# Rows of biases spread by TensorE, and the first norm's work shared by groups, in a fused layernorm, expert and attention kernel

**Profile.** The page is one execution under the profiler, slowest core; times in us unless marked ns, Lnnn a source line. Parts: engine busy times, 40 slices in busy tenths (PEclk is TensorE's granted clock), DMA queues, the critical chain, the costliest instruction groups (busy, mean ns, idle before and its releaser), DMA issues.

```text
span 214.1 us, 3740 instructions
## 1 busy us (share of the span) xinstructions
PE 157.0 (73%) x1063; PEld 126.5 (59%) x1063; DVE 119.4 (56%) x613; ACT 73.2 (34%) x231; POOL 94.2 (44%) x115
## 2 busy tenths in 40 slices
PE   0008999999969898667999974204869999999910
PEld 0003449999968782234778752102329999999910
DVE  1798912534447430356898898898303646556520
ACT  2019005353425220046756662311015353433400
POOL 8050077777300002788841303777700355463750
PEclk9999999999999999999999997555899999999995
DMA  4999615959897641111129701122488999888000
GB/s 120 305 363 303 199 32 190 366 133 376 162 387 273 248 158 34 53 37 37 37 80 317 205 0 37 39 100 100 177 277 255 312 335 300 295 305 304 3 5 0
DMA packets 28133, 38.86 MB, mean 181 GB/s; under 512 B 3381, under 2 KB 21722, under 8 KB 28113
## 3 DMA queue, kind: packets, MB, share of 16 engines
q1 hardware_dynamic: 23248, 31.83, 44.1%
q0 software_dynamic: 2752, 5.74, 9.6%
q10 hardware_dynamic: 2112, 1.05, 1.6%
HBM read 12.06 MB, written 9.25 MB: 100 GB/s over the span
## 4 chain that ended last, share of the span: by engine, by line
PE 45%; DVE 18%; DMA 11%; POOL 11%; issue 6%; SPq 3%; ACT 1%; POOLq 1%
PE bank L578 16%; PE bank L589 15%; POOL yin L361 5%; DMA spare<-blocks 3%; PE bank L528 3%; DVE norm L733 2%; DMA rows<-in_L_attn_x 2%; POOL rs L347 2%; PE bank L560 2%; POOL sorted L372 2%; DMA sorted<-rows,pos 2%; PE bank L638 2%; DMA stage<-blocks 1%; DVE stats L727 1%; PE bank L629 1%
## 5 line engine op out<-in xcount | busy, mean ns | idle before, releaser
L381 POOL DMA_INDIRECT out<-ybuf,xin x23 | 22.6, 983 | 30.3 <-DVE ybuf L1078 25.7
L528 PE MATMUL bank<-ident 128*128 128x512 f32 x52 | 28.1, 688 | 5.3 <-DMA yin<-sorted,pos 3.1
L441 ACT ACTIVATE xt<-bank 128x128 f32<-128x128 f32 x46 | 13.0, 286 | 54.9 <-PE bank L560 53.3
L354 POOL DMA_INDIRECT xin<-y,source x23 | 22.2, 966 | 20.4 <-DVE source L996 13.7
L361 POOL DMA_INDIRECT yin<-sorted,pos x16 | 16.5, 1030 | 31.4 <-DMA sorted<-ybuf 27.6
L539 PE MATMUL bank<-onehot,ones 128*128 128x128 bf16 (+3 forms) x4 | 0.9, 220 | 29.6 <-DVE onehot L814 29.6
L528 PEld LDWEIGHTS bank<-ident 128*128 128x128 f32 x52 | 10.9, 222 | 19.4 <-issue 11.6
L418 ACT ACTIVATE rows<-rows,shift,rstd 128x128 f32<-128x128 f32 x32 | 12.7, 480 | 26.9 <-DVE shift L768 26.9
L372 POOL DMA_INDIRECT sorted<-rows,pos x16 | 15.7, 978 | 13.5 <-DVE pos L869 9.1
L1062 DVE TENSOR_SCALAR hid<-bank,blocks 128x128 f32<-128x128 f32 x32 | 9.0, 345 | 20.7 <-PE bank L578 20.7
L578 PE MATMUL bank<-xt,stage 128*128 128x128 f32 x144 | 19.2, 276 | 1.3 <-DMA stage<-blocks 0.9
(11 more groups left out here) (174 smaller groups left out, 319.9 us busy)
## 6 DMA issues: line engine op xcount, KB each, us to landing
stage<-blocks SPq DMA_DIRECT2D x18, 578.0 KB, 3.9
spare<-blocks SPq DMA_DIRECT2D x12, 578.0 KB, 4.3
sorted<-empty_row SPq DMA_DIRECT2D x1, 2990.0 KB, 13.2
xin<-sorted SPq DMA_DIRECT2D x23, 130.0 KB, 3.3
blocks<-in_L_ffn_W SPq DMA_DIRECT2D x4, 512.0 KB, 7.9
blocks<-in_L_ffn_W SPq DMA_DIRECT2D x8, 256.0 KB, 8.1
sorted<-ybuf SPq DMA_DIRECT2D x23, 64.0 KB, 3.0
rows<-in_L_attn_x SPq DMA_DIRECT2D x4, 256.0 KB, 3.8
```

The costliest lines, as they stand in the source:

```text
L354: G.indirect_dma_start(xin[:, t % XIN, 0:D], None, y_d, bass.IndirectOffsetOnAxis(ap=source[:, t:t + 1].bitcast(U32), axis=0)).then_inc(xi ...
L381: G.indirect_dma_start(out_d.rearrange("b s d -> (b s) d"), bass.IndirectOffsetOnAxis(ap=xin[:, t % XIN, ID:ID + 1].bitcast(U32), axis=0), ...
L441: A.activation(xt[:, t % 3], xt_ps[t % 2], ACT.Copy).then_inc(s["xt_copied"], 1)
L528: MM(bank[3][:].rearrange("p (a n) -> p a n", a=4), ident32[:], ident32[:].rearrange("p (a n) -> p a n", a=1).to_broadcast([P, 4, P]), sta ...
```

**Old kernel.**

| what | value |
|---|---|
| median of 3 runs | 214.47 us |
| the profiled execution | 216.01 us |
| its span | 214.1 us |
| TensorE matmul, busy | 157.0 us (73%) |
| VectorE, busy | 119.4 us (56%) |
| GpSimd, busy | 94.2 us (44%) |
| ScalarE, busy | 73.2 us (34%) |
| chain that ended last, by engine | PE 45%, DVE 18%, DMA 11%, POOL 11% |

**Computes.**

```python
x = L0_attn_x                      # 8 x 256 x 128, float32
x = x + 0.5 * ffn(layernorm(x), wr, br, W1, b1, W2, b2)
x = x + attn(layernorm(x), Wq, bq, Wk, bk, Wv, bv, Wg, bg, Wo, bo)
x = x + 0.5 * ffn(layernorm(x), wr, br, W1, b1, W2, b2)

# ffn: every token goes to one of 8 experts
keys = einsum('btd,d->bt', x, wr) + br
expert_idx = mod(floor(keys).astype(int32), 8)
h = relu(x @ W1[e] + b1[e])        # 128 -> 512
y = h @ W2[e] + b2[e]              # 512 -> 128, kept where expert_idx == e
# attn: linear attention with 16 heads of 8, elu(.)+1 on q and k, a sigmoid gate, output projection
```

**Change tried.** Router weights and their bias now come as one row of 129 numbers, which a matmul with a column of ones spreads over 128 partitions into PSUM; VectorE copies it to SBUF. The second bias of the experts comes as one row of 1024 numbers, and two matmuls spread it. The attention's biases come to 3 partitions instead of 128. For the first norm, variance and power are done for each group of four tiles; the products of group 1 with the router weights are done by GpSimd and summed by ScalarE, and VectorE does the dots of the other three groups. In `route_first` one copy goes, and the work on extra expert blocks moves behind `slot_sources`, or to `bases` in the second layer. SyncE waits for `te_ready` instead of `routed` ahead of the weight copies.

```diff
@@ sync
-                    sp.dma_start(wrb[:], wr_d.rearrange("(a n) -> a n", a=1).to_broadcast([P, D])).then_inc(route_in, 16)
-                    sp.dma_start(brb[:], br_d.to_broadcast([P, 1])).then_inc(route_in, 16)
+                    sp.dma_start(wr_row[0:1, 0:D], wr_d.rearrange("(a n) -> a n", a=1)).then_inc(route_in, 16)
+                    sp.dma_start(wr_row[0:1, D:D + 1], br_d).then_inc(route_in, 16)
...
-                    sp.dma_start(bias_rows[:, i, :], b.rearrange("(a n) -> a n", a=1).to_broadcast([P, D])).then_inc(wa_in, 16)
+                    sp.dma_start(bias_rows[:, i, :], b.rearrange("(a n) -> a n", a=1).to_broadcast([BIAS_PARTS, D])).then_inc(wa_in, 16)
...
-            sp.dma_start(b2raw[:].rearrange("p e d -> p (e d)"),
-                         b2_d.rearrange("(a e) d -> a (e d)", a=1).to_broadcast([P, E * D])).then_inc(b2_in, 16)
+            sp.dma_start(b2raw[:], b2_d.rearrange("(a e) d -> a (e d)", a=1)).then_inc(b2_in, 16)
...
-            sp.wait_ge(routed, 1)
+            sp.wait_ge(te_ready, 1)
@@ gpsimd
+            def products(g):
+
+                pool.wait_ge(x_in[g], 16)
+                pool.wait_ge(wr_ready, 1)
+                G.tensor_tensor(norm[:, group(g), :], xres[:, group(g), :],
+                                wrb.rearrange("p (a n) -> p a n", a=1).to_broadcast([P, GT, D]), ALU.mult
+                                ).then_inc(products_ready, 1)
+
             root(0)
+            products(SHARED)
+            for g in range(1, GROUPS):
+                root(g)
@@ scalar
+            act.wait_ge(products_ready, 1)
+            for j in range(GT * SHARED, GT * SHARED + GT):
+                ins = A.activation(yin[:, j, :], norm[:, j, :], ACT.Identity, accum_out=dots[:, j:j + 1])
+            ins.then_inc(dots_summed, 1)
@@ tensor
             pe.wait_ge(consts_done, 1)
+            pe.wait_ge(route_in, 32)
+            MM(wr_ps, ones32[0:1, :], wr_row[0:1, :], start=True, stop=True).then_inc(wr_spread, 1)
             rank_tokens(0)
             pe.wait_ge(b1_in, 16)
             T(b1_ps, b1raw[:], ident32[0:E * FC, 0:E * FC]).then_inc(b1_turned, 1)
+            pe.wait_ge(b2_in, 16)
+            for i in range(2):
+                ins = MM(b2_ps[i], ones32[0:1, :], b2raw[0:1, i * E * D // 2:(i + 1) * E * D // 2], start=True, stop=True)
+            ins.then_inc(b2_spread, 1)
             fill_wide(4)
             find_sources()
             fill_wide(5)
@@ vector, route_first
                 V.tensor_tensor_scan(scan[:, 0:n], ones32[:, 0:n], r_ps[:, 1, 0:n], 0.0, ALU.mult, ALU.add)
-                V.tensor_copy(tot[:, 0:n], r_ps[:, 1, 0:n])
...
-                V.tensor_tensor(past[p][:], extra_no[:], extra_end[p][:].rearrange("p (a e) -> p a e", a=1).to_broadcast([P, NX, E]),
-                                ALU.is_ge)
...
-                V.tensor_reduce(te_sum[p][:], past[p][:], AX.X, ALU.add)
...
+            def extra_experts(p):
+
+                f = PARTS[p][0]
+                step(V.tensor_tensor(past[p][:], extra_no[:],
+                                     extra_end[p][:].rearrange("p (a e) -> p a e", a=1).to_broadcast([P, NX, E]), ALU.is_ge))
+                ins = V.tensor_reduce(te_sum[p][:], past[p][:], AX.X, ALU.add)
                 if p == 0:
-                    V.tensor_scalar(te[:, f], te_sum[p][:], float(E - 1), None, ALU.min)
+                    step(ins)
+                    V.tensor_scalar(te[:, f], te_sum[p][:], float(E - 1), None, ALU.min).then_inc(te_ready, 1)
+                else:
+                    signal(ins)
@@ vector, the start
             for i in range(GROUPS):
                 dve.wait_ge(x_in[i], 16)
-                ins = tile_stats(0, GT * i, GT)
+                step(tile_stats(0, GT * i, GT))
+                variance(0, GT * i, GT)
+                if i == 1:
+                    dve.wait_ge(wr_spread, 1)
+                    V.tensor_copy(wr_all[:], wr_ps).then_inc(wr_ready, 1)
+            dve.wait_ge(wr_ready, 1)
+            V.tensor_reduce(wrsum[:], wrb, AX.X, ALU.add)
+            for i in range(GROUPS):
+                if i != SHARED:
+                    ins = tile_dots(GT * i, GT)
             step(ins)
-            variance(0, 0, TT)
-            dve.wait_ge(route_in, 32)
-            V.tensor_reduce(wrsum[:], wrb[:], AX.X, ALU.add)
-            step(tile_dots(0, TT))
+            dve.wait_ge(dots_summed, 1)
             raw_key(0)
-            inverse_root(0)
+            inverse_root(0, GROUPS)
```

More of the change, by code:

```diff
@@ L41 @@
 HEAD = 8
+BIAS_PARTS = 3
 EPS = 1e-5
@@ L44 @@
 GT = TT // GROUPS
+SHARED = 1
 ID, ROW, WIDE = D, D + 4, D + 4 + D
@@ L86, in build @@
         w1, w2 = blocks[:, :, W1:W1 + F], blocks[:, :, W2:W2 + F]
-        b1raw, b2raw = sb("b1raw", [E * FC, P]), sb("b2raw", [P, E, D])
+        b1raw, b2raw = sb("b1raw", [E * FC, P]), sb("b2raw", [1, E * D])
         wa = sb("wa", [P, 4, D])
         wo, bgh = sb("wo", [P, D]), sb("bgh", [P, 1])
-        bias_rows, bias_hi, bias_mid = sb("bias_rows", [P, 4, D]), sb("bias_hi", [P, 4, D], BF16), sb("bias_mid", [P, 4, D], BF16)
-        bias_sel, bias_parts = sb("bias_sel", [P, 4, D]), sb("bias_parts", [P, 5, D], BF16)
+        bias_rows, bias_hi, bias_mid = sb("bias_rows", [BIAS_PARTS, 4, D]), sb("bias_hi", [BIAS_PARTS, 4, D], BF16), sb("bias_mid", [BIAS_PARTS, 4, D], BF16)
+        bias_sel, bias_parts = sb("bias_sel", [BIAS_PARTS, 4, D]), sb("bias_parts", [BIAS_PARTS, 5, D], BF16)
         bias_out = bias_parts[:, 3:5, :].rearrange("p a n -> p (a n)")
-        wrb, brb, wrsum = sb("wrb", [P, D]), sb("brb", [P, 1]), sb("wrsum", [P, 1])
+        wr_row, wr_all, wrsum = sb("wr_row", [1, D + 1]), sb("wr_all", [P, D + 1]), sb("wrsum", [P, 1])
+        wrb, brb = wr_all[:, 0:D], wr_all[:, D:D + 1]
         ident32 = sb("ident32", [P, P])
@@ L155, in build @@
         b1_ps = bank[7][:, 0:E * FC]
+        wr_ps = bank[3][:, 0:D + 1]
+        b2_ps = [bank[i][:] for i in (4, 5)]
         source_ps = bank[6][:, 2 * E * TT:2 * E * TT + NT]
@@ L167, in build @@
         NORM1 = [(t, PER_BATCH) for t in range(0, TT, PER_BATCH)]
-        ROOTS = [(0, 0, TT)] + [(1, t, m) for t, m in NORM1] \
+        NORM0 = [(0, t, GT) for t in range(0, TT, GT)]
+        ROOTS = NORM0 + [(1, t, m) for t, m in NORM1] \
             + [(2, 0, HT), (2, HT, TT - PER_BATCH - HT), (2, TT - PER_BATCH, PER_BATCH)]
-        FIRST1, FIRST2 = 1, 1 + len(NORM1)
+        FIRST1, FIRST2 = GROUPS, GROUPS + len(NORM1)
+        RSTD1, RSTD2 = 1, 1 + len(NORM1)
         norm1_of = lambda t: next(g for g, (t0, m) in enumerate(NORM1) if t0 <= t < t0 + m)
@@ L180, in build @@
         y_in = [sem(f"y_in{i}") for i in range(len(NORM1))]
-        route_in, b1_in, b2_in, w_in, wa_in = sem("route_in"), sem("b1_in"), sem("b2_in"), [[sem(f"w{i}_in{k}") for k in range(n)] for i, n in ((1, E // 2), (2, E))], sem("wa_in")
+        route_in, wr_spread, wr_ready, b1_in, b2_in, w_in, wa_in = sem("route_in"), sem("wr_spread"), sem("wr_ready"), sem("b1_in"), sem("b2_in"), [[sem(f"w{i}_in{k}") for k in range(n)] for i, n in ((1, E // 2), (2, E))], sem("wa_in")
         empty_set, filled = sem("empty_set"), sem("filled")
-        rows_out, row_hot_ready, source_done, source_ready = sem("rows_out"), sem("row_hot_ready"), sem("source_done"), sem("source_ready")
+        rows_out, source_done, source_ready = sem("rows_out"), sem("source_done"), sem("source_ready")
+        row_hot_ready = sem("row_hot_ready")
+        products_ready, dots_summed = sem("products_ready"), sem("dots_summed")
         consts_done, dve_step, pool_step = sem("consts_done"), sem("dve_step"), sem("pool_step")
-        b1_turned, bias_ready, wa_ready = sem("b1_turned"), sem("bias_ready"), sem("wa_ready")
+        b1_turned, b2_spread, bias_ready, wa_ready = sem("b1_turned"), sem("b2_spread"), sem("bias_ready"), sem("wa_ready")
         var_ready, pow_ready, rstd_ready = sem("var_ready"), sem("pow_ready"), sem("rstd_ready")
@@ L188, in build @@
         dispatched = [sem(f"dispatched{p}") for p in range(len(PARTS))]
-        onehot_ready, ranked, routed = sem("onehot_ready"), sem("ranked"), sem("routed")
+        onehot_ready, ranked, routed, te_ready = sem("onehot_ready"), sem("ranked"), sem("routed"), sem("te_ready")
         L = [{n: sem(f"f{f}_{n}") for n in ("xt_done", "xt_copied", "h_done", "act_relu", "dve_relu", "y_done", "y_evac", "y_added")}
@@ L466, in attention_rows @@
             def attention_rows(b):
-                act.wait_ge(rstd_ready, FIRST1 + 1 + norm1_of(PER_BATCH * b))
+                act.wait_ge(rstd_ready, RSTD1 + 1 + norm1_of(PER_BATCH * b))
                 for j in range(PER_BATCH * b, PER_BATCH * (b + 1)):
@@ L506, in _ @@
                 if i == HALF_TURN + 1:
-                    act.wait_ge(rstd_ready, FIRST2 + 1)
+                    act.wait_ge(rstd_ready, RSTD2 + 1)
                     rows_normal(1, 0)
@@ L512, in _ @@
             for p, t0, t1 in ((p, t0, t1) for p, (f, t0, t1) in enumerate(PARTS) if p >= 2):
```

(50 more changed lines are left out.)

**Estimate beforehand.** The prediction took the first 27 us, where VectorE's chain feeds TensorE, and the gathers starting there to set everything after. It summed 214.5 - 0.8 (earlier start) - 0.3 (weight-copy wait) to about 213.4 us, range 211.7 to 214.9 us.

**After the run.** Slower: a run takes 3.4% more time than it did.

The changed kernel took 222.89 us, the median of 4 runs (222.22 to 223.81), where the kernel before took 214.87 us beside it (4 runs, 214.06 to 216.02). The ratio is 1.034, with a 95% interval of 1.029 to 1.039: slower by over 3%, where 213.4 us in a range of 211.7 to 214.9 us had been forecast.

What follows compares the result with a forecast made beforehand.

Steps and rivals of the forecast that it cites:

- VectorE would have its one-hot rows about 2.4 us earlier: Routing front: fewer dots, earlier aggregates and work moved off the chain give VectorE its one-hot rows about 2.4 us sooner.
- four dots fewer: First norm and routing on VectorE: four dots fewer, at about 0.22 us a tile, save 0.9 us.
- the shared-out aggregates: First norm on VectorE: aggregates of three groups done while loads still arrive save another 0.9 us.
- the powers in four pieces: First norm: power in four pieces behind GpSimd's products ends close to the last dot, neither helping nor costing much.
- TensorE would not follow: Front: two bias-spreading matmuls add four slow instructions, so TensorE's wide work still ends at 23.2 us, as now.
- twelve instructions: TensorE ahead of the one-hot matmuls: five slow and seven fast, about 7.5 us, from 15.7 to 23.2 us.
- one-hot matmuls that need not keep VectorE's pace: Front: one-hot rows all ready, so their matmuls needn't keep VectorE's 3.66 us for 16; gain 0.5 to 1 us.
- the weight copy that TensorE waits on: TensorE's one wait of 1.8 us on a weight copy: fewer broadcast bytes may shorten it by 0.3 us.
- That start moves the whole rest: After the front: the 0.5 to 1 us gained at the one-hot matmuls carries through everything behind them.
- the change acts in the first 27 us: Opening claim: the change acts only where VectorE's chain feeds TensorE; everything after hangs on the gathers starting there.
- a late bias row: Front, way to a slower result: bias row behind weight loads holds TensorE about 1 us longer, giving 215.3 us.
- A clock that fell: Rival in the narrow-matmul run: other timing of earlier stages lowers the clock; narrow matmuls cost nothing, 214.5 us, turns 4.05 us.

**Why the prediction was wrong.**

The main cause of the loss is one that the forecast of 213.4 us didn't price at all: the attention's bias matmuls read 3 partitions instead of 128. There are four of them in each of the 8 turns, between float32 matmuls that use all 128 rows. With this edit alone, made to the kernel before, the time was 220.82 us, 1.028 of it (1.018 to 1.038), and with the 3 partitions put back to 128 in the changed kernel it fell from 222.89 us to 216.73 us. A steady turn took 4.06 us with 128 rows and 4.95 us with 3. With the edit alone the way from the first turn's q bias (the bias matmul of the queries, one in each turn) to the eighth's took 33.9 us instead of 29.5 us, and that is 4.4 us of the 4.6 us by which that profile's span was longer. The other part of the loss is small: with the 128 rows put back the changed kernel still took 1.007 of the time before, and 0.028 and 0.007 make 0.035, where the full change measured 0.034.

The timelines show where the 0.89 us come from. Before, a bias matmul's weights were loaded while the matmul ahead of it ran; from one key-and-value bias to the next it took 0.54 us. With 3 rows the weight loader stood idle for 0.33 us first, and the step took 0.84 us. There are two such steps in a turn (0.60 us); the output bias and what follows took 0.76 us instead of 0.55 us, and the q bias started 0.09 us later behind the matmul ahead of it. Two more shifts of 0.09 us, behind the q bias and ahead of the first key-and-value bias, go opposite ways. That makes 0.90 us. The load of 3 rows was no longer than one of 128 (91 ns against 99 ns on average); only its place changed. With 64 rows the cost was as with 3 (0.85 us for the step, 222.62 us), with 96 rows as with 128 (0.54 us for the step, 217.97 us).

So the cost doesn't grow as fewer rows are used: 0.85 us for the step with 64, 0.84 us with 3. Nor does it come from the few rows as such. The four float32 instructions that spread the second bias use one row. Where they ran at the fast pace (with the spread behind the one-hot matmuls), the loads of the last two started 0.43 us apart after 0.24 us of idle time, just as the loads of wide matmuls on 128 rows do. Between the last of the four and the first wide matmul behind them, though, the loader stood idle for 1.50 us in the changed kernel, and for 0.52 us when the four used 128 rows too. In these traces the cost stands at the passage between matmuls of 128 rows and those of 1, 3 or 64: with bias matmuls of 3 and of 64 rows the loader stands idle for 0.33 us, almost to the end of the matmul ahead, in front of three of the four in a steady turn, and with those of 96 rows it doesn't (0.3 us in all ahead of the 16 key-and-value bias loads, where 3 rows had 4.2 us). Why such a passage costs this, no run here shows.

The prediction's steps, one by one:

- It said that VectorE would have its one-hot rows about 2.4 us earlier. Right: they start at 20.48 us instead of 22.94 us. The key came 1.8 us earlier, from four dots fewer and the shared-out aggregates; the powers in four pieces ended at 11.25 us, before the last dot.
- It said that TensorE would not follow, as the two matmuls that spread the second bias go ahead of its wide matmuls. Right in kind, but the term was mis-sized: twelve instructions were put at 7.5 us, five slow and seven fast, and took 9.0 us (15.58 to 24.56 us), some eight slow and four fast. The sum had let the spread's four instructions on one row bring the fast pace nearer as wide ones do. With the spread on one row the weight loads of the wide instructions behind it started 0.85 us apart up to 22.84 us. With the biases of attention on 128 partitions, and the spread over 128 rows in the same place, they were 0.43 us apart from 19.92 us on, TensorE came to the one-hot matmuls at 22.92 us, and the first gather started at 25.52 us. With the spread moved behind the one-hot matmuls instead it started at 25.71 us. The times were 214.04 and 213.96 us, 0.994 and 0.993 of the kernel before, where the same kernel without either repair took 216.73 us, 1.007 of it.
- It gave 0.5 to 1 us for one-hot matmuls that need not keep VectorE's pace. They did run closer together, 0.135 us apart instead of 0.22 us, but started 1.25 us later, so the first gather came 0.4 us earlier in the profile of the changed kernel and not at all (27.31 us against 27.36 us) with the attention's biases put back. That is why the kernel without the narrow matmuls had no gain; it still took 1.007 of the time before (1.003 to 1.011). Its profiled execution was 1.3 us longer in span (215.4 against 214.1 us), and one step from q bias to q bias took 6.32 us in it instead of 5.02 us, with a mean granted clock of 0.57 from 98 to 102 us. Whether that is also what makes its median 1.6 us longer stays open.
- It gave 0.3 us for the weight copy that TensorE waits on. The wait went from 1.8 us to 1.6 us.
- "That start moves the whole rest" is the step that failed most, and with it the opening, that the change acts in the first 27 us. It treated all that follows the gathers as unchanged, while the change also touched four matmuls in every turn of attention, where TensorE is busy nearly all the time (29.4 of 30 us with the narrow matmuls alone). That is some 6 of the 9.5 us between forecast and measurement. The start also doesn't move the rest one for one. With the two repairs of the spread, over 128 rows and behind the one-hot matmuls, the first gather came 1.8 and 1.6 us earlier than without, the last matmul of the first expert layer ended 2.3 and 1.6 us earlier (78.14 and 78.82 us instead of 80.46 us), but the first turn's q bias came 0.8 us earlier and 0.15 us later (91.94 and 92.87 us instead of 92.72 us), and from it to the eighth's it took 27.7 and 27.6 us instead of 30.5 us. The granted clock, on average over a stretch, was low at other places: 0.57 and 0.59 from 84 to 92 us instead of 0.79, and 1.00 from 98 to 102 us instead of 0.57. So how much of the gain of these repairs is the earlier gather, and how much is where the clock fell, isn't shown.
- The way to the other side that it named, a late bias row, didn't happen: TensorE began the spread at 15.58 us, right behind the small transpose. By the prediction's own terms that way gave 215.2 us and not 215.3 us (214.5 + 1 - 0.3).

A clock that fell was a rival cause. In the changed kernel's profile the granted clock was 0.50 from 98 to 104 us. TensorE's waits at the first turns don't tell why: they were up to 0.92 us long at a time, and up to 0.90 us in the kernel before, whose clock stayed at 1.00 from 92 to 125 us. The second and third steps from q bias to q bias took 7.58 and 5.85 us where the kernel before had 5.02 and 3.92 us. That profile therefore has 2.7 us in its first turns (4.5 us more in these two steps, less 0.9 us for each) that the steady turns don't explain. But falls came in other kernels too: with the narrow matmuls alone it was 0.72 on average from 86 to 92 us and 1.00 from 97 to 127 us, and with 128 rows in the changed kernel it was 0.81 from 97 to 106 us. The kernel before has mean clocks of 0.912 to 0.942 over its own runs. So the fall isn't needed for the loss; whether the narrow matmuls make it more frequent was not settled.

**What to carry to other kernels.**

Count what stands around a small matmul, not only what it does: here a contraction over 3 rows between matmuls of 128 rows left the weight loader idle for 0.33 us and its load in the open, and with zero rows up to 128 the kernel took 6 us less. With 96 rows the steady turn took 4.06 us, as with 128, and with 64 it took 4.95 us, as with 3. Loading few partitions and still keeping the operand at full height may be the best of both, but no run here did that. Ahead of a forecast that "the start moves the rest", list every changed instruction that repeats in the rest, and multiply.

**What was not expected of the hardware.**

The bias matmul of 3 rows is itself listed at about the same time as that of 128 (285 ns against 273 ns on average), so that a reader of the busy times alone would see little; the loss shows in the distance between starts and in the weight loader's idle time:

```profile
L667 PEld LDWEIGHTS bank<-bias_parts,ones 3*128 3x128 bf16 x16 | 1.5, 91 | 4.2 <-issue 3.3
...
L637 PEld LDWEIGHTS bank<-bias_parts,ones 128*128 128x128 bf16 x16 | 1.6, 99 | 0.2
```

These are groups by line, after and before. The idle time ahead of the 16 loads went from 0.2 to 4.2 us.

At the start of the kernel the granted clock stands at 1.00 from the first microsecond (and from there to 24 us), and yet the wide float32 instructions run 0.85 us apart at first and 0.43 us later. Four instructions on one row ahead of them brought the change of pace little nearer: counted from the first wide load it came after 4.2 us with the attention's biases on 128 partitions, after 3.6 us in the changed kernel, and after 4.3 us in the kernel before, which has no spread. Four on 128 rows brought it nearer by 3.7 us (from 23.64 to 19.92 us, in two kernels with the attention's biases on 128 partitions that differ only in this spread and its load). Each is one execution: in the changed kernel itself, with the same start, the change of pace came at 22.84 us, and so 2.9 us is the smaller figure. The weight loads with the spread on one row:

```profile
17.63 0.33 PEld L636 LDWEIGHTS bank<-b2raw,ones 1*128 1x128 f32 x1 [0.52 <-issue]
19.47 0.50 PEld L552 LDWEIGHTS bank<-ident 128*128 128x128 f32 x2 [1.50 <-issue]
...
23.64 0.19 PEld L552 LDWEIGHTS bank<-ident 128*128 128x128 f32 x1 [0.26 <-issue]
```

and on 128 rows:

```profile
17.65 0.34 PEld L636 LDWEIGHTS bank<-b2raw,ident 128*128 128x128 f32 x1 [0.52 <-issue]
18.51 0.34 PEld L552 LDWEIGHTS bank<-ident 128*128 128x128 f32 x1 [0.52 <-issue]
19.36 0.32 PEld L552 LDWEIGHTS bank<-ident 128*128 128x128 f32 x1 [0.52 <-issue]
19.92 0.19 PEld L552 LDWEIGHTS bank<-ident 128*128 128x128 f32 x1 [0.24 <-issue]
```

They show both effects. The load behind a spread on one row has 1.50 us of idle time ahead of it instead of 0.52 us, and the short loads, of 0.19 us, begin later.
